# A three-layer graph attention kernel: the dot products of items 1 to 3 on TensorE, a rewritten prologue and first step, and another order of the buffers

## The edit

The dot products si and sj of items 1, 2 and 3 move from VectorE to TensorE: TensorE transposes the item's features, ScalarE copies them out of PSUM (`copy_xT`), TensorE multiplies them with the columns of the attention weights (`aT`, a new small load), and VectorE copies the eight columns of results to `sij` (`take_s`). Item 3 gets its scores from rows in PSUM like items 0 to 2, and no longer by a store and a load through DRAM. VectorE's prologue has another order, and its first step is written out as `first_body`. ScalarE's prologue and first step have another order as well, with features and exponentials at other chunks. The load of W2raw is issued after those of x of item 2 and adj of item 1, and adj of item 2 ahead of the rows. In all steps TensorE transposes e at chunk 5 in place of 6, and ScalarE copies it at chunk 5, ahead of `add_si`, in place of 6. Where there is SBUF, the large buffers come first, behind a filler of 1920 bytes, and the small ones last; xs to junk then start on multiples of 2048 bytes. The branches `if start` of the old first step are taken out of VectorE's body (not shown), as are the declarations of semaphores.

```diff
@@ -64,31 +64,22 @@
             return ctx.enter_context(nc.semaphore(name))
+        sb("align", [P, 480])
         xs = sb("xs", [P, ITEMS, GPI, D])
         masked = sb("masked", [P, ITEMS, GPI, P], U8)
-        sij = sb("sij", [P, ITEMS, 2 * GPI])
         W1hi = sb("W1hi", [P, KD, HID], F32R)
         W1lo = sb("W1lo", [P, KD, HID], F32R)
         W2hi = sb("W2hi", [P, KH, D], F32R)
         W2lo = sb("W2lo", [P, KH, D], F32R)
         W1raw = sb("W1raw", [P, KD, HID])
         W2raw = sb("W2raw", [P, KH, D])
-        ab = sb("ab", [P, L])
         rows = sb("rows", [P, 2, 7, D])
-        b1c = sb("b1c", [P, L, KH])
-        g1c = sb("g1c", [P, L, KD])
-        be1c = sb("be1c", [P, L, KD])
-        ident = sb("ident", [P, P])
         xin = sb("xin", [P, GPI, D])
         adjin = sb("adjin", [P, GPI, P], I32)
-        ssc = sb("ssc", [P, 2, GPI])
         t = sb("t", [P, P, GPI])
         e = sb("e", [P, GPI, P])
         eT = sb("eT", [P, GPI, P])
-        negm = sb("negm", [P, GPI])
-        den = sb("den", [P, GPI])
-        rden = sb("rden", [P, GPI])
         r = sb("r", [P, GPI, D])
         hres = [sb(f"hres{b}", [P, GPI, D]) for b in range(2)]
@@ -98,6 +89,17 @@
         Ghi = [sb(f"Ghi{b}", [P, TOK], F32R) for b in range(4)]
         Glo = [sb(f"Glo{b}", [P, TOK], F32R) for b in range(4)]
         junk = sb("junk", [P, 2, D], BF16)
+        sij = sb("sij", [P, ITEMS, 2 * GPI])
+        ab = sb("ab", [P, L])
+        b1c = sb("b1c", [P, L, KH])
+        g1c = sb("g1c", [P, L, KD])
+        be1c = sb("be1c", [P, L, KD])
+        ident = sb("ident", [P, P])
+        aT = sb("aT", [P, 2, KD])
+        ssc = sb("ssc", [P, 2, GPI])
+        negm = sb("negm", [P, GPI])
+        den = sb("den", [P, GPI])
+        rden = sb("rden", [P, GPI])
         st0 = sb("st0", [P, GPI, 6])
         st1 = sb("st1", [P, GPI, 6])
@@ -288,18 +294,20 @@
             load_aw(0, s_const)
             load_adj(0)
             sp.dma_start(ab[:, :], attn_b.partition_broadcast(P)).then_inc(s_ab, 16)
+            sp.dma_start(aT[:, :, :].rearrange("p a k -> p (a k)"), attn_w[0].rearrange("(c p) -> p c", p=P),
+                         allow_slow_non_contiguous=True).then_inc(s_at, 16)
             sp.dma_start(W1raw[:, :, :], W1[0].rearrange("(k p) f -> p k f", p=P)).then_inc(s_w1raw, 16)
-            sp.dma_start(W2raw[:, :, :], W2[0].rearrange("(c p) d -> p c d", p=P)).then_inc(s_w2raw, 16)
             load_x(2)
             load_adj(1)
+            sp.dma_start(W2raw[:, :, :], W2[0].rearrange("(c p) d -> p c d", p=P)).then_inc(s_w2raw, 16)
             for dst, src in ((g1c, g1), (be1c, beta1), (b1c, b1)):
                 sp.dma_start(dst[:, :, :], src.rearrange("l (k p) -> p l k", p=P),
                              allow_slow_non_contiguous=True).then_inc(s_const2, 16)
             load_x(3)
+            load_adj(2)
             load_rows(0, s_rows)
             load_aw(1, s_rows)
             load_rows(1, s_rows)
-            load_adj(2)
             load_adj(3)
             with sp.Fori(HEAD, ITEMS) as n:
@@ -379,8 +387,8 @@
             rstd(0, mv0, in_mv, ve0, rs0, in_rs)
             rstd(1, mv0, in_mv, ve0, rs0, in_rs)
+            rstd(2, mv0, in_mv, ve0, rs0, in_rs)
             rstd1(0)
-            rstd(2, mv0, in_mv, ve0, rs0, in_rs)
             rstd(3, mv0, in_mv, ve0, rs0, in_rs)
             def output(n, g):
@@ -438,18 +446,18 @@
             def add_si(n, p):
                 act.wait_ge(s_copied, n + 1)
-                act.wait_ge(sj_loaded, 16 * (n - 2))
+                act.wait_ge(sj_loaded, 16 * (n - 3))
                 for q in range(GPI):
                     nc.scalar.activation(t[:, :, q], t[:, :, q], ACT.Identity, bias=ssc[:, p, q:q + 1]).then_inc(t_ready, 1)
             def store_sj(n, g):
                 act.wait_ge(dots_done, 2 * GPI * (n + 1))
-                after(act, sj_loaded, 16 * (n - 3))
+                after(act, sj_loaded, 16 * (n - 4))
                 nc.scalar.dma_start(sj_dram, sij[:, g, GPI:2 * GPI]).then_inc(sj_stored, 16)
             def load_sj(n):
-                act.wait_ge(sj_stored, 16 * (n - 2))
+                act.wait_ge(sj_stored, 16 * (n - 3))
                 act.wait_ge(exp_done, GPI * n)
                 nc.scalar.dma_start(t[:, :, :].rearrange("p j q -> p (j q)"),
                                     sj_dram.rearrange("j q -> (j q)").partition_broadcast(P)).then_inc(sj_loaded, 16)
@@ -458,6 +466,12 @@
                 act.wait_ge(et_ready, n + 1)
                 after(act, agg_ready, BANKS * n)
                 nc.scalar.copy(eT[:, :, :], rows_e[:, 1, :].rearrange("p (q j) -> p q j", q=GPI)).then_inc(et_copied, 1)
+
+            def copy_xT(n, rows_x, xT):
+
+                act.wait_ge(xt_psum, n)
+                after(act, s_psum, n - 1)
+                nc.scalar.copy(xT[:, :, :], rows_x[:, :, :]).then_inc(xt_copied, 1)
             def normalise1(n, rt=r):
@@ -507,13 +521,15 @@
             features(0)
             features(1)
             w1_hi_part(0, 0, KH)
+            copy_xT(1, F[:, 0, :, :], G)
             exps(0)
             copy_eT(0)
             w2_hi_part(0, 0, KH)
             exps(1)
+            features(2)
             copy_eT(1, U)
-            nc.scalar.activation(warm[:, :], epsc[:, :], ACT.Gelu)
             normalise1(0, xin)
+            copy_xT(2, F[:, 0, :, :], G)
             act.wait_ge(s_const2, 16 * CONSTS2)
             for k in range(KD):
                 act.wait_ge(ht_psum, k + 1)
@@ -521,19 +537,35 @@
                     act.wait_ge(ht_first, 1)
                 nc.scalar.activation(Hhi[0][:, k, :], F[:, 1, k, :], ACT.Identity, bias=be1c[:, 0, k:k + 1],
                                      scale=g1c[:, 0, k:k + 1]).then_inc(h_act, 2)
-            features(2)
+            nc.scalar.activation(warm[:, :], epsc[:, :], ACT.Gelu)
+            features(3)
             def body(l, i, p):
                 n, nxt, far, last = at(l, i, 0), at(l, i, 1), at(l, i, 2), at(l, i, 3)
                 for c in range(KH):
                     gelu(n, l, c)
                     start = l == 0 and isinstance(i, int) and i == 0
-                    if c == 1 and start:
-                        features(3)
+                    if start:
+                        if c == 2:
+                            act.wait_ge(h_lo, KD)
+                            copy_xT(3, T, hT)
+                            normalise1(nxt)
+                        if c == 3:
+                            act.wait_ge(s_psum, 3)
+                            affine_h(nxt, 0, 1)
+                        if c == 4:
+                            exps(far)
+                        if c == 5:
+                            copy_eT(far)
+                        if c == 6:
+                            features(4)
+                        if c == KH - 1:
+                            exps(last)
+                        continue
                     if c == 1:
                         if last_of_layer(l, i):
                             w1_hi_part(l + 1, 0, 2)
-                        if first_of_layer(l, i) and not start:
+                        if first_of_layer(l, i):
                             w2_hi_part(l, 4, 5)
                     if c == 2 and nxt is not None:
...
-                            exps(far)
                         if last is not None:
                             load_sj(last)
                         if input_group(l, i, 4) is not None:
                             features(input_group(l, i, 4))
                     if c == 5:
+                        if far is not None:
+                            copy_eT(far)
                         if last is not None:
                             add_si(last, 1 - p)
                         if last_of_layer(l, i):
                             w1_hi_part(l + 1, 2, 5)
-                        if first_of_layer(l, i) and not start:
+                        if first_of_layer(l, i):
                             w2_hi_part(l, 5, KH)
                     if c == 6:
-                        if far is not None:
-                            copy_eT(far)
                         if last_of_layer(l, i):
                             w1_hi_part(l + 1, 5, 7)
@@ -596,6 +626,13 @@
                             op1=ALU.mult, accum_out=sij[:, g, a * GPI + q:a * GPI + q + 1]).then_inc(dots_done, 1)
+            def take_s(n, rows_s):
+
+                dve.wait_ge(s_psum, n)
+                nc.vector.tensor_scalar(sij[:, n, :].rearrange("p (a q) -> p a q", a=2),
+                                        rows_s.rearrange("p (q a) -> p a q", a=2), 1.0, None,
+                                        ALU.mult).then_inc(dots_done, 2 * GPI)
+
             def statistics0(n):
                 if isinstance(n, int) and n < HEAD:
@@ -803,48 +840,78 @@
             mask(0)
             big_mask(0)
             scores(0, T)
-            dots(1, 1, 0)
-            copy_s(1, 1, 1, 0)
             mask(1)
             big_mask(1)
```

(152 more changed lines are left out.)

## The computation

```python
def _layernorm(x, eps=1e-05):
    m = jnp.mean(x, -1, keepdims=True); v = jnp.var(x, -1, keepdims=True)
    return (x - m) / jnp.sqrt(v + eps)

# x (64, 128, 256) f32; adj (64, 128, 128) i32; three layers; W1[l] (256, 1024), W2[l] (1024, 256)
def reference(x, adj, attn_w, attn_b, W1, b1, W2, b2, g1, beta1, g2, beta2):
    mask = adj.astype(f32) + eye(128) > 0
    h = maximum(_layernorm(x), 0)
    y = h
    for l in range(3):
        si = y @ attn_w[l, :256]
        sj = y @ attn_w[l, 256:]
        scores = si[:, :, None] + sj[:, None, :] + attn_b[l]
        scores = where(scores >= 0, scores, 0.2 * scores)
        scores = where(mask, scores, -inf)
        agg = einsum('bij,bjd->bid', softmax(scores), y)
        hh = layernorm(y + agg) * g1[l] + beta1[l]
        ff = gelu_exact(hh @ W1[l] + b1[l]) @ W2[l] + b2[l]
        y = layernorm(hh + ff) * g2[l] + beta2[l]
    return x + y
```

## The kernel as it stood

| what | value |
|---|---|
| median of 3 runs | 1276.13 us |
| the profiled execution, its own time | 1275.52 us |
| its span in the profile | 1273.4 us |
| busy over the span: TensorE, VectorE, ScalarE, GpSimd | 97%, 91%, 83%, 45% |
| TensorE busy in 40 slices, tenths | 4789999999999999999999999999999999999997 |
| VectorE busy in 40 slices, tenths | 7899999999999899989998999899989998998766 |
| granted TensorE clock in 40 slices, tenths | 9899999999999999999999999999999999999999 |
| TensorE busy at 80 to 105 us, at 900 to 1200 us | 25.00 of 25 us, 300.00 of 300 us |
| chain that ended last: TensorE, VectorE, issue | 73%, 11%, 9% |
| first W1 matmul | 37.25 us |

### One profiled run, no edit

One profiled execution on the slowest core, in us unless ns is written; L12 is line 12 of the kernel. 1 busy time (PEld: TensorE's weight loads), 2 busy tenths in 40 slices (PEclk: granted clock), 3 DMA queues, 4 the chain that ended last, 5 costly groups with the idle time before them and its releaser, 6 DMA issues.

```text
span 1273.4 us, 26883 instructions
## 1 busy us (share of the span) xinstructions
PE 1235.3 (97%) x7940; PEld 1117.2 (88%) x7940; DVE 1153.7 (91%) x2988; ACT 1061.3 (83%) x1938; POOL 573.9 (45%) x536
## 2 busy tenths in 40 slices
PE   4789999999999999999999999999999999999997
PEld 3678898888899989999999999998999999999996
DVE  7899999999999899989998999899989998998766
ACT  5689899898988898888888888888888888888853
POOL 1334445444544444445344434443555555455543
PEclk9899999999999999999999999999999999999999
DMA  7112111111200004000000000000111121112112
GB/s 205 60 42 59 35 34 41 58 33 33 92 9 9 10 18 121 9 8 17 8 8 8 17 8 9 15 12 10 43 49 42 43 72 50 41 55 61 42 34 83
DMA packets 58187, 51.05 MB, mean 40 GB/s; under 512 B 13456, under 2 KB 51216, under 8 KB 58128
## 3 DMA queue, kind: packets, MB, share of 16 engines
q1 hardware_dynamic: 44880, 38.17, 10.0%
q10 hardware_dynamic: 13248, 12.16, 3.5%
HBM read 41.83 MB, written 8.48 MB: 40 GB/s over the span
## 4 chain that ended last, share of the span: by engine, by line
PE 73%; DVE 11%; issue 9%; POOL 3%; ACT 2%; DVEq 1%; DMA 0%; ACTq 0%; POOLq 0%
PE F L1038 32%; PE U L1013 32%; PE T L988 5%; PE T L997 3%; DVE junk L594 1%; DVE Glo L710 1%; PE T L981 1%; DVE st L606 1%; DVE xs L757 1%; POOL Hlo L372 1%; POOL rs L354 1%; DVE xs L749 1%; DVE st L699 1%; POOL Glo L377 1%; DVE r L692 1%
## 5 line engine op out<-in xcount | busy, mean ns | idle before, releaser
L1038 PE MATMUL F<-W2hi,Ghi 128*128 128x256 f32 x1536 | 443.6, 289 | 5.8 <-DVE Glo L710 5.8
L1038 PE MATMUL F<-W2lo,Ghi 128*128 128x256 f32 x1536 | 429.5, 280 | 0.0
L1038 PE MATMUL F<-W2hi,Glo 128*128 128x256 f32 x1536 | 429.1, 279 | 0.0
L501 ACT ACTIVATE G<-U,b1c 128x512 f32<-128x512 f32 x384 | 264.5, 689 | 156.3 <-PE U L1013 152.5
L377 POOL TENSOR_TENSOR Glo<-G,Ghi 128x512 fp32r<-128x512 f32 x96 | 134.9, 1405 | 417.6 <-ACT Ghi L503 417.6
L1038 PEld LDWEIGHTS F<-W2hi,Ghi 128*128 128x128 f32 x1536 | 290.3, 189 | 22.3 <-issue 8.7
L1038 PEld LDWEIGHTS F<-W2lo,Ghi 128*128 128x128 f32 x1536 | 290.4, 189 | 12.9
L1038 PEld LDWEIGHTS F<-W2hi,Glo 128*128 128x128 f32 x1536 | 290.1, 189 | 0.0
L710 DVE TENSOR_TENSOR Glo<-G,Ghi 128x512 fp32r<-128x512 f32 x288 | 199.4, 693 | 85.1 <-ACT Ghi L503 84.8
L503 ACT ACTIVATE Ghi<-U,b1c 128x512 fp32r<-128x512 f32 x384 | 263.6, 686 | 0.0
L1013 PE MATMUL U<-Hhi,W1hi 128*128 128x512 f32 x768 | 244.7, 400 | 2.6 <-ACT Hhi L522 2.6
(11 more groups left out here) (86 smaller groups left out, 1811.0 us busy)
## 6 DMA issues: line engine op xcount, KB each, us to landing
t<-sj_dram ACTq DMA_DIRECT2D x45, 256.0 KB, 3.2
xs<-in_x_dram SPq DMA_DIRECT2D x16, 512.0 KB, 4.3
xin<-in_x_dram SPq DMA_DIRECT2D x15, 512.0 KB, 3.8
out_dram<-xs SPq DMA_DIRECT2D x15, 512.0 KB, 4.6
adjin<-in_adj_dram SPq DMA_DIRECT2D x16, 256.0 KB, 2.8
W1raw<-in_L_gnn_W_dram SPq DMA_DIRECT2D x3, 1024.0 KB, 9.6
W2raw<-in_L_gnn_W_dram SPq DMA_DIRECT2D x3, 1024.0 KB, 12.0
rows<-in_L_gnn_attn_w_dram SPq DMA_DIRECT2D x3, 256.0 KB, 6.5
```

The lines of the kernel that those rows point to most:

```text
L501: nc.scalar.activation(G[:, c % 2, :], U[:, c % 2, :], ACT.Gelu, bias=b1c[:, l, c:c + 1]).then_inc(gelu_done, 1)
L1038: last = nc.tensor.matmul(F[:, p, b, d0:d0 + D], g[:, toks], w[:, c, :], start=(c == 0 and q % PER == 0 and at_ == 0), stop=(c == KH - 1 a ...
```

## Forecast, written ahead of the run

TensorE was taken as the bound from about 71 us, waiting for VectorE before that. Terms 4 + 3 + 0.5 - 1.5 - 1 = 5 us earlier, all carried to the end, gave 1271 us, range 1266 to 1275.5 us.

## Timing with the edit

Run time stayed within half a per cent, up by 0.39%.

The change made the kernel slower: 1280.93 us (median of 8 runs, 1280.41 to 1283.93) against 1276.32 us, a ratio of 1.0039 with a 95% interval of 1.0028 to 1.0049. I had predicted 1271 us.

A forecast was written before the change was run, and what follows sets the result against it.

The forecast's parts named there:

- The layout of the buffers I take to be worth nothing, as no row shows a cost of it.: Buffer order in SBUF, whole kernel: claimed to bring neither gain nor loss, so no time was counted for it.
- the wrong sign: Whole kernel: predicted faster, at 1271 us; chances faster 0.70, within 0.2% 0.19, slower 0.11.
- The rival I named, a late W2raw.: Start: W2raw lands at 26.3 us, first W1 matmul 3 us later, 6 us off the gain, 1277 us; no separate chance.
- VectorE loses the dot products, TensorE the waits for them, and all comes 5 us earlier.: Start, before about 71 us: fewer VectorE dot products cut TensorE's waits; 5 us earlier, all carried to the end.
- 3 of the 5.2 us for Glo to go: TensorE's waits before W2 matmuls, 37.2 to 75 us: some 3 of 5.2 us go, as VectorE keeps other work.
- not 4: First W2 matmul, at 47.97 us before: can start about 4 us sooner as the 3.9 us dot product wait falls away.
- About 1.5 us of work is added on TensorE.: TensorE, 37.2 to 75 us: 8 transposes and small matmuls added, about 1.5 us.
- the first W1 matmul, which I had expected up to 1 us sooner: Item 0's chain ahead of the first W1 matmul: moves by under 1 us, counted as 0.5 us of gain.

## Looking back

### Why the prediction was wrong

Main cause: the new layout of the buffers slows TensorE in every step. With the changed kernel's instructions and the old order of buffers the time was 1268.91 us, against 1280.93 us with the new order; with the instructions of the kernel before and the new order alone it was 1288.35 us against 1275.76. The layout costs 12.0 to 12.6 us and the rewritten start gains 6.9 us, which makes +5.1 to +5.7 us; measured was +4.6 us, 1280.93 against 1276.32 us.

- **"The layout of the buffers I take to be worth nothing, as no row shows a cost of it."** This step failed, and it alone gave the wrong sign. No row could have shown a cost: the kernel before happened to have the good layout, small buffers between the large ones, so that Ghi and Glo lay 832 bytes off from W2 modulo 2048 bytes. The absence of a wait in a profile says nothing of what a new address brings. TensorE was busy 300 of 300 us at 900 to 1200 us both before and after, with 1949 matmuls and then 1923. A change of 0.28 us in 25.4 us, 1.1%, repeated in 48 steps, outweighs a start of 80 us. I should have counted the layout as the strongest way to the other side, with a price per step times 48, instead of the load of W2raw.
- **What in the layout costs.** Not the multiple of 2048 bytes: with all buffers moved down by 1920 bytes the time stayed at 1280.95 us. It is how buffers lie to each other, in the main the distance between what a W2 matmul reads as stationary operand (Ghi, Glo) and as moving one (W2hi, W2lo). An unused buffer of 64 bytes ahead of G, Ghi and Glo gave 1273.17 us, two thirds of the loss; the same 64 bytes ahead of the hidden activations, which shifts both groups, gave 1268.51 us, all of it. The other way round, with the old order and 1216 bytes ahead of G, which brings Ghi to W2's remainder, it took 1285.53 us. The W2 matmuls then start 119 to 120 ns apart, against a mean of 116. This last kernel lost 0.35 us a step where the new order loses 0.26, although its hidden activations lie off from W1. That doesn't fit W1 against the hidden activations as the cause of the last third. G at another place than the hidden activations fits, with 0.09 us a step, but no run moves these alone, and the cause of that third stays open. That the step's order did it (transposes of e at chunk 5) is ruled out by the 1268.91 us.
- **Another engine's contention?** In the traces before and after, I sorted the distances of the W2 matmuls (the second to the twelfth of a chunk, 300 to 900 us) by what ran at their start. During Gelu into G they were 115.9 ns before (636 of them) and 119.7 ns after (618), during Gelu into Ghi 115.1 and 119.5 ns, with ScalarE idle 116.9 ns (75) and 119.7 ns (60), and with VectorE and GpSimd both idle 113.3 ns (95) and 120.0 ns (118). Whatever runs beside, the new layout is the slower. In a middle step TensorE alone reads W2hi and W2lo, so as far as the runs go it is TensorE's own pair of reads; DMA was not sorted. The Trainium skill says of this pair, in "TensorE: Matmul & The Clock Gate", section "Step-by-step: what each phase is for", that TensorE has two read ports and that "Loading the next tile's weights doesn't steal SBUF read bandwidth from the running matmul". The measurement differs for this fp32r kernel in that the same loads and matmuls start 120 or 116 ns apart by the places of their buffers alone, and the measurement decides. Whether it is the load that holds up the matmul, or something else that hangs on the places, no run shows.
- **VectorE loses the dot products, TensorE the waits for them, and all comes 5 us earlier.** Right in mechanism and somewhat too small: 6.9 us with the layout held as before, and the second step's transposes came 7.8 us sooner. Both waits went (3.9 us for the dot products, 5.2 us for Glo, from 37.2 to 75 us). Three terms were off. I had expected 3 of the 5.2 us for Glo to go, and all of it went. W2 starts 2.8 us sooner (47.97 to 45.18), not 4: TensorE now waits 1.4 us for ScalarE there, whose first Gelu still comes behind the table load and the features of item 3. And I had left out the clock: at 40 to 50 us the granted clock was 0.67 and is now 1.00, so that the first twelve W2 matmuls take 1.52 us (45.18 to 46.70) instead of 2.71 (47.97 to 50.68). At 45 to 50 us it was 0.91 to 1.00 in the eight profiles with the rewritten start and 0.53 and 0.82 in the two with the old one, so some of this differs from execution to execution.
- **About 1.5 us of work is added on TensorE.** Too low. In the first step the eight transposes of item 3's features take 0.8 us at the full clock (44.39 to 45.18), but its dot products take another 1.7 us (48.09 to 49.80): 16 passes with a weight load of 128 columns each, for two columns of result a call. And the first W1 matmul, which I had expected up to 1 us sooner, starts at 37.87 us instead of 37.25. The dot products of item 2 stand right ahead of it and don't set that: TensorE still waits 0.3 us for Hhi behind them. The scaled input of item 0, from which Hhi is made, was ready 1.3 us later than before (34.14 against 32.84 us).
- **The rival I named, a late W2raw.** It didn't happen. I had taken a late W2raw, 12.0 us after its issue, to hold up the first W1 matmul by 3 us; it landed 5.9 us after its issue at 14.21 us. ScalarE rounded it at 22.26 us, 1.3 us later than before, behind a copy that was itself later, and the exponentials behind it were 0.1 us late.

### What to carry to other kernels

Where TensorE is the bound, treat the addresses of its operands as part of the schedule: buffers whose sizes are all multiples of 2048 bytes, put side by side, give the stationary and the moving operand the same place modulo 512 bytes, and here that cost 1%. An unused 64 bytes between the weights and the activations is a cheap trial; here 64 bytes ahead of hT, the first of the hidden activations, took 12 us of 1281 off. And when one diff holds a schedule and a layout, price the layout by the step and time the two apart; a busy share of 100% on both sides hides such a loss, so compare counts of matmuls in equal stretches, or starts, not durations.

### What was not expected of the hardware

- W2 matmuls of 256 columns in fp32r start 113 to 122 ns apart at the full clock with the old distance (from the second to the twelfth of a chunk, means by place), and in the changed kernel, where the operands' places differ by multiples of 512 bytes, 117 to 121 ns, in most places 120.
- Two of VectorE's groups changed duration with the layout, with no consequence: Glo from a mean of 686 to 786 ns and the last normalisation from 647 to 551 ns at 400 to 1000 us. It is the layout: with the old instructions and the new order they took 785 and 556 ns, with the new instructions and the old order 685 and 646 ns. TensorE waited 0.2 us for Glo in the whole span after. The group of Glo in these two kernels, the old instructions first:

```profile
L712 DVE TENSOR_TENSOR Glo<-G,Ghi 128x512 fp32r<-128x512 f32 x141 | 110.7, 785 | 42.6 <-ACT Ghi L505 42.5
```

```profile
L746 DVE TENSOR_TENSOR Glo<-G,Ghi 128x512 fp32r<-128x512 f32 x142 | 97.3, 685 | 40.6 <-ACT Ghi L516 40.5
```
- A matmul with two moving columns isn't cheap: 16 of them took 1.84 us, and one weight load of 128 columns stands ahead of each (16 loads, 191 ns each in the mean).
